# Compressed interaction network on one core: first-layer weights in ten parts, early pair products spread over the groups, last block's group 8 and final sums on VectorE

## Chip, cores, metric

One NeuronCore of a Trainium2 chip runs the whole kernel. The metric is the time of one execution on the device, in microseconds (us), as the median of several runs. Before the change it is 1266.47 us (three runs, 1264.89 to 1267.24).

## What is computed

The input x has 1024 samples, 39 fields and 16 columns (1024 x 39 x 16); with N = 1024 * 16 = 16384 rows (sample, column) every row has 39 numbers. Three layers of 128 outputs each follow one rule:

```
out = einsum('bid,bjd,ijs->bsd', x0, xk, w) + bias     # x0 is always the input
xk  = out                                              # next layer's second factor
res = concatenate([layer 1, layer 2], axis=1), summed over d
```

Layer 0 has xk = x (39 x 39 pairs, weights w0), layers 1 and 2 have xk of 128 numbers (39 x 128 pairs, weights w1 and w2). The output is the sum over the 16 columns of layers 1 and 2, 1024 x 256.

## The kernel before, in words

**Tiling.** The 16384 rows are cut into 32 chunks of 512 (`CH`), a chunk into 4 blocks of 128 rows (`BPC`), so 128 blocks. A block is worked off in 10 *groups* q of four fields (group 9 has three), which makes 40 *slots* in a chunk: slot 10 is group 0 of block 1. Below, g10 is the first group of block 1, g20 the first of block 2.

**Layer 0** (`make_pairs`, L343, and `layer0`, L422). DVE multiplies x with a shifted copy into z, in seven tiles t of up to 117 partitions; PE multiplies z with w0s into the PSUM bank o0_p, seven matmuls that add up. ACT rounds the result to the high half o0h (`split_o0`, L276), DVE makes the rest o0l (`split_low`, L356). Chunk 0 is cut into three *stages* of 128, 128 and 256 columns (`FIRST`): stage 0 feeds block 0, stage 1 block 1, stage 2 blocks 2 and 3. Stage 3 is chunk 1. z has three buffers, so a product waits for the matmul three products before.

**Layer 1** (`group`, L432). For a group PE does three matmuls of 512 columns: o0h with w1h, o0h with w1l, o0l with w1h, into one of five PSUM banks p (`RING`). w1h is w1 rounded by ACT (`high_weights`, L271), w1l is the remainder, made by DVE or POOL (`low_weights`, L157). The result of groups 1, 3, 6 and 8 (`ACT_GROUPS`) is scaled by x on ACT into tm (`scale_group`, L282) and summed by POOL (L245 to L259); the other six groups are scaled and summed by DVE in acc (`mac_group`, L365). POOL's last two steps add acc to hs (L255) and fold hs into o1t (L259). PE can begin a group only when the user of the same bank, five groups earlier, has been taken by ACT or DVE.

**Layers 1 and 2, output** (`g_sum`, L456, `copy_g`, `layer2`). PE multiplies o1t with a block-diagonal matrix xd of x and ones, ACT copies the result to gs, and after 40 blocks `layer2` multiplies gs with w2. For the last 8 blocks this is 78 matmuls at the very end (L505).

**Order of the work.** Nothing is scheduled by a program: each engine runs its own list, and semaphores join them. What goes between the groups is set by tables from slot to work. In chunk 0 ACT rounds a part of w1 ahead of each of its groups (`ACT_WEIGHTS`), DVE makes the remainder of parts 0, 2 and 4 ahead of slots 0, 4 and 7 (`DVE_WEIGHTS`), POOL that of parts 1 and 3. The seven products of stage 1 stand together ahead of slot 8 (`DVE_FIRST`), and those of stage 2 ahead of slot 18, with PE's seven matmuls behind slots 9 and 19 (`PE_FIRST`). Stage 3 goes to slots 22 to 34 (`DVE_SECOND`, `PE_SECOND`). From chunk 1 on, every chunk has the same list.

w1 comes in as five parts of 8 fields (512 KB each, `W1P`), issued by SP ahead of the x of stages 1 and 2. Group q of block 0 waits for the high and the low half of its part:

```
pe.wait_ge(w1h_ready, fields_of(q)[-1] // W1P + 1)
pe.wait_ge(w1l_ready[fields_of(q)[-1] // W1P], 1)
```

Of the kernel before, what the change touches and what calls it, by code (L numbers as in the profile page):

```python
# [543 lines left out]
```

## Time and profile before

| | |
|---|---|
| median of three runs | 1266.47 us |
| the profiled execution | 1266.72 us |
| its span, from the first to the last instruction | 1264.8 us |
| PE busy | 1228.1 us (97%) |
| DVE busy | 983.5 us (78%) |
| ACT busy | 659.8 us (52%) |
| POOL busy | 812.1 us (64%) |
| granted TensorE clock, mean | 0.995 |

The span leaves out 1.9 us of the profiled execution. Engines are named PE (TensorE matmul), PEld (its weight load), DVE (VectorE), ACT (ScalarE), POOL (GpSimd) and SP (SyncE); a q behind a name (SPq, ACTq) marks the issue of a transfer. Lines L are those of the kernel before.

### The profile page before, as it was taken

The page shows a single profiled execution, that of the slowest core. Times are in us where ns is not written, and L with a number is a line of the kernel's source. Part 1 is how long each engine was busy: PE and PEld are TensorE (multiplying, and loading weights), DVE is VectorE, ACT ScalarE, POOL GpSimd, SP SyncE. Part 2 cuts the span into 40 slices and gives each one's busy share as a digit, 9 for nine tenths or more (in the row PEclk, how much of TensorE's full clock was granted, in tenths as well). Part 3 has the DMA queues.
Part 4 walks back from the last instruction along what each step waited for, and adds up shares of the span by engine and source line. Part 5 has one row for each costly group of instructions (what it writes and reads, how often), then busy time and mean ns, then how long its engine had stood idle before and what let it go on. Part 6 is the DMA issues. An engine that isn't in the chain of part 4 may idle for free.

```text
span 1264.8 us, 18794 instructions
## 1 busy us (share of the span) xinstructions
PE 1228.1 (97%) x4884; PEld 910.1 (72%) x4884; DVE 983.5 (78%) x3223; ACT 659.8 (52%) x2219; POOL 812.1 (64%) x776
## 2 busy tenths in 40 slices
PE   4899999999999999999999999999999999999997
PEld 3677777777777777777777777777777777777776
DVE  4788888888886488888888887388888888887383
ACT  3355555555554255555555555255555555555263
POOL 3466776676766277766676766267666777677274
PEclk9999999999999999999999999999999999999998
DMA  6541112222211111112222111121112222110000
GB/s 173 187 150 54 37 39 60 61 62 61 57 54 41 39 54 54 28 55 62 62 61 62 50 55 33 48 57 46 34 60 62 62 62 58 52 52 26 11 1 3
DMA packets 63214, 72.23 MB, mean 57 GB/s; under 512 B 25975, under 2 KB 34810, under 8 KB 62851
## 3 DMA queue, kind: packets, MB, share of 16 engines
q1 hardware_dynamic: 62127, 70.05, 19.1%
q10 hardware_dynamic: 980, 0.99, 0.3%
q8 instruction: 39, 0.64, 0.2%
q14 instruction: 68, 0.56, 0.1%
HBM read 69.95 MB, written 1.05 MB: 56 GB/s over the span
## 4 chain that ended last, share of the span: by engine, by line
PE 97%; issue 1%; DVE 1%; DMA 1%; ACT 0%; POOL 0%; ACTq 0%; POOLq 0%; DVEq 0%
PE p L452 24%; PE p L453 23%; PE p L454 23%; PE o_p L429 15%; PE g_p L466 5%; PE y_p L479 5%; PE y_p L505 1%; DMA tm<-w 1%; DVE z L354 0%; DVE w1l L161 0%; ACT tm L291 0%; DVE acc L379 0%; POOL su L249 0%; ACT o0h L280 0%; DVE w0s L385 0%
## 5 line engine op out<-in xcount | busy, mean ns | idle before, releaser
L379 DVE SCALAR_TENSOR_TENSOR acc<-p,xn,acc 128x128 f32<-128x128 f32 x2688 | 741.9, 341 | 201.6 <-PE p L454 199.7
L291 ACT ACTIVATE tm<-p,xn 128x128 f32<-128x128 f32 x2048 | 584.3, 368 | 540.4 <-PE p L454 497.0
L452 PE MATMUL p<-w1h,o0h 128*128 128x512 f32 (+1 forms) x1280 | 626.1, 489 | 17.8 <-issue 11.8
L249 POOL TENSOR_TENSOR su<-su,tm 128x512 f32<-128x512 f32 x256 | 343.9, 1343 | 247.6 <-ACT tm L291 247.6
L453 PE MATMUL p<-w1l,o0h 128*128 128x512 f32 (+1 forms) x1280 | 500.9, 391 | 0.0
L454 PE MATMUL p<-w1h,o0l 128*128 128x512 f32 (+1 forms) x1280 | 500.6, 391 | 0.0
L452 PEld LDWEIGHTS p<-w1h,o0h 128*128 128x128 f32 x1280 | 241.9, 189 | 132.8 <-issue 50.6
L453 PEld LDWEIGHTS p<-w1l,o0h 128*128 128x128 f32 x1280 | 242.7, 190 | 99.1 <-issue 52.2
L454 PEld LDWEIGHTS p<-w1h,o0l 128*128 128x128 f32 x1280 | 241.7, 189 | 52.6
L245 POOL TENSOR_TENSOR su<-tm 128x512 f32<-128x512 f32 x128 | 184.5, 1442 | 135.0 <-ACT tm L291 134.5
L429 PE MATMUL o_p<-z,w0s 117*128 117x512 f32 (+4 forms) x476 | 231.8, 574 | 11.4 <-DVE z L354 11.4
L354 DVE TENSOR_TENSOR z<-xs,xa 117x512 f32<-117x512 f32 (+4 forms) x238 | 184.7, 780 | 3.3 <-PE o_p L429 2.6
L251 POOL TENSOR_TENSOR hs<-su 128x256 f32<-128x256 f32 x128 | 110.5, 863 | 10.0
L255 POOL TENSOR_TENSOR hs<-hs,acc 128x256 f32<-128x256 f32 x128 | 102.5, 801 | 18.2 <-DVE acc L379 8.7
L429 PEld LDWEIGHTS o_p<-z,w0s 117*128 117x128 f32 (+1 forms) x476 | 90.1, 195 | 32.9 <-DVE w0s L385 9.5
L466 PE MATMUL g_p<-xd,o1t 128*128 128x320 f32 x256 | 90.4, 435 | 4.2 <-POOL o1t L259 4.2
L301 ACT ACTIVATE gs<-g_p 128x320 f32<-128x320 f32 x128 | 56.9, 444 | 33.6 <-PE g_p L466 30.8
L259 POOL TENSOR_TENSOR o1t<-hs 128x128 f32<-128x128 f32 x128 | 63.5, 496 | 10.0
L479 PE MATMUL y_p<-gs,w2s 128*128 128x320 f32 x234 | 67.2, 433 | 0.0
L466 PEld LDWEIGHTS g_p<-xd,o1t 128*128 128x128 f32 x256 | 48.4, 190 | 15.8 <-POOL o1t L259 4.6
L479 PEld LDWEIGHTS y_p<-gs,w2s 128*128 128x128 f32 x234 | 44.1, 190 | 17.1 <-ACT gs L301 0.8
L379 DVE SCALAR_TENSOR_TENSOR acc<-p,xn,b1row 128x128 f32<-128x128 f32 x128 | 43.6, 341 | 11.8 <-PE p L454 11.8
(19 smaller groups left out, 132.6 us busy)
## 6 DMA issues: line engine op xcount, KB each, us to landing
xs<-xp SPq DMA_DIRECT2D x186, 234.0 KB
xa<-xq SPq DMA_DIRECT2D x31, 234.0 KB
xs<-xp SPq DMA_DIRECT2D x31, 156.0 KB
xd<-xt SPq DMA_DIRECT2D x256, 9.8 KB, 1.7
w2s<-w SPq DMA_DIRECT2D x1, 2496.0 KB, 14.3
xn<-xt SPq DMA_DIRECT2D x1, 2418.0 KB, 11.5
gs<-w SPq DMA_DIRECT2D x4, 512.0 KB, 9.2
xs<-xp SPq DMA_DIRECT2D x2, 351.0 KB
```

Source lines behind the costliest of these rows:

```text
L245: pool.tensor_tensor(su[:, :], tm[:, 0, :], tm[:, 1, :], ALU.add).then_inc(pool_done, 1)
L249: pool.tensor_tensor(su[:, :], su[:, :], tm[:, k, :], ALU.add).then_inc(pool_done, 1)
L251: pool.tensor_tensor(hs[:, :, :].rearrange("p a s -> p (a s)"), su[:, 0:2 * S], su[:, 2 * S:4 * S], ALU.add).then_inc(pool_done, 1)
L291: mul = act.activation(tm[:, k, S * j:S * j + S], p_p[g % RING][:, S * j:S * j + S], ACT.Copy, scale=xn[:, b, i:i + 1])
L354: dve.tensor_tensor(z[0:p, u % ZR, 0:e - a], xs[0:p, t, a:e], xa[0:p, c % 2, a:e], ALU.mult)\
L379: dve.scalar_tensor_tensor(out=dst, in0=src, scalar=xn[:, b, i:i + 1], in1=dst if n else b1row[:, :], op0=ALU.mult, op1=ALU.add)\
L429: pe.matmul(o0_p[:, a:e], w0s[0:p, t, :], z[0:p, u % ZR, 0:e - a], start=(t == 0), stop=(t == NT - 1))\
L452: pe.matmul(dst, high, wh, start=True, stop=False)
L453: pe.matmul(dst, high, wl, start=False, stop=False)
L454: pe.matmul(dst, low, wh, start=False, stop=True).then_inc(p_ready, 1)
L466: pe.matmul(g_p[:, 0:GB * FX], o1t[:, b % 2, :], xd[:, c % 2, k, :, :].rearrange("p b f -> p (b f)"), start=True, stop=True).then_inc(g_su ...
L479: mm = pe.matmul(y2_p[:, 0:n], w2s[:, i, :], gs[:, i, 0:n], start=(i == 0), stop=(i == F - 1))
```

## The change

1. w1 comes in ten parts of 4 fields (one group each). ACT rounds parts 0 to 2, then the first `split_o0`, then parts 3 to 5 ahead of slot 0, parts 6 and 7 ahead of slot 1, and 8 and 9 ahead of slot 3. DVE makes the low half of parts 0, 2, 4, 6 and 8, POOL of 1, 3, 5, 7 and 9.
2. SP issues the x of stage 1 ahead of part 7, and the first diagonal ahead of the small bias row. The eight transfers that put the ones into the first half of xd move from SP to ACT, ahead of ACT's first arithmetic; the bias b1 as a column is not loaded any more.
3. The sum of the two halves of w0 is made for tiles 0 and 1 first, and the first two products and matmuls go ahead before the rest of it.
4. Products of stages 1, 2 and 3 and their matmuls are spread, one to three to a slot (slots 4 to 8, 11 to 17, 28 to 34 on DVE).
5. In the last block group 8 is scaled by DVE, so POOL adds three tiles, not four, and the last two sums (`hs + acc`, and the fold to o1t) are made by DVE.

```diff
-W1P = 8
+W1P = 4
-DVE_GROUPS = tuple(q for q in range(NQ) if q not in ACT_GROUPS)
...
+def act_groups(b):
+
+    return ACT_GROUPS if b < NB - 1 else ACT_GROUPS[:-1]
...
-PE_FIRST = {(a - 1) * NQ + 9: st for st, (a, e) in enumerate(FIRST) if a}
-DVE_FIRST = {(a - 1) * NQ + 8: st for st, (a, e) in enumerate(FIRST) if a}
-FIRST_END = FIRST[-1][0] * NQ + 2
-DVE_SECOND = {FIRST_END + t: t for t in range(NT)}
-PE_SECOND = {FIRST_END + 2 + 2 * t: t for t in range(NT)}
-SPLIT_FIRST = {a * NQ: st for st, (a, e) in enumerate(FIRST) if a}
+DVE_FIRST = {4: ((1, 0),), 5: ((1, 1), (1, 2)), 6: ((1, 3),), 7: ((1, 4), (1, 5)), 8: ((1, 6),)}
+PE_FIRST = {6: ((1, 0), (1, 1), (1, 2)), 7: ((1, 3),), 8: ((1, 4), (1, 5)), 9: ((1, 6),)}
+DVE_FIRST.update({11 + t: ((2, t),) for t in range(NT)})
+PE_FIRST.update({12 + t: ((2, t),) for t in range(NT)})
+DVE_FIRST.update({28 + t: ((3, t),) for t in range(NT)})
+PE_FIRST.update({29 + t: ((3, t),) for t in range(NT)})
+SPLIT_FIRST = {10: 1, 19: 2}
...
-ACT_WEIGHTS = {1: (1,), 3: (2,), 5: (3,), 7: (4,)}
-DVE_WEIGHTS = {0: (0,), 4: (2,), 7: (4,)}
+ACT_WEIGHTS = {0: (3, 4, 5), 1: (6, 7), 3: (8, 9)}
+DVE_WEIGHTS = {2: 6, 4: 8}
...
+        def set_ones(eng, k):
+
+            eng.wait_ge(ones_set, 2)
+            with nc.allow_non_contiguous_dma(reason="single ones, once"):
+                for b in range(GB):
+                    eng.dma_start(xd[D * b:D * b + D, k, :, b, F:FX], ones[0:D, :]).then_inc(ones_in[k], 16)
...
             for q in range(NW):
+                if q == 7:
+                    load_pairs(1)
                 at = w1_part(q)
                 sp.dma_start(w1raw[:, at, :], w1[:, at, :]).then_inc(w1_in[q], 16)
-            load_pairs(1)
             load_pairs(2)
+            load_diagonal(0)
...
             sp.dma_start(xn[:, BPC:NB, :], xt[:, BPC:NB, :]).then_inc(xn_in[1], 16)
+            set_ones(sp, 1)
             load_diagonal(1)
...
-            for q in (1, 3):
+            for q in range(1, NW, 2):
                 low_weights(pool, q)
...
-                for k in (2, 3):
+                for k in range(2, len(act_groups(b))):
...
+                if b == NB - 1:
+                    break
...
             act.dma_start(b1row[:, :], b1.rearrange("(a s) -> a s", a=1).broadcast_to([128, S])).then_inc(b1_in, 16)
+            set_ones(act, 0)
...
-            high_weights(0)
-            act.wait_ge(bias_in, 48)
+            for q in range(3):
+                high_weights(q)
+            act.wait_ge(bias_in, 32)
             split_o0(0)
...
+            pair_weights(0, 2, R3)
+            make_pairs(0, 0)
+            make_pairs(0, 1)
+            pair_weights(2, NT - 1, R3)
+            pair_weights(NT - 1, NT, rows_of(NT - 1))
+            for t in range(2, NT):
                 make_pairs(0, t)
+            for q in (0, 2):
+                low_weights(dve, q)
+            dve.wait_ge(bias_in, 32)
             split_low(0)
+            low_weights(dve, 4)
...
+            dve.wait_ge(pool_done, (NB - 1) * POOL_OPS + 3)
+            dve.wait_ge(mac_done, (NB - 1) * ND + len(dve_fields(NB - 1)))
+            dve.tensor_tensor(hs[:, :, :], hs[:, :, :], acc[:, (NB - 1) % 2, :, :], ALU.add).then_inc(last_ready, 1)
+            dve.wait_ge(last_ready, 1)
+            dve.wait_ge(g_summed, NB - 2)
+            dve.tensor_tensor(o1t[:, (NB - 1) % 2, :], hs[:, 0, :], hs[:, 1, :], ALU.add).then_inc(last_ready, 1)
...
+                if b == NB - 1:
+                    pe.wait_ge(last_ready, 2)
+                else:
+                    pe.wait_ge(pool_done, (b + 1) * POOL_OPS)
```

ACT's list from its last issue of a transfer on to the end of block 0, before (w1h is the rounded w1, gs the buffer in which w1 arrives, tm a scaled group):

```order
L274 ACT_TABLE_LOAD
L274 ACTIVATE w1h<-gs 128x1024
L280 ACTIVATE o0h<-o_p,bias 128x128
L274 ACTIVATE w1h<-gs 128x1024
L291 ACTIVATE tm<-p,xn 128x128 x4
L274 ACTIVATE w1h<-gs 128x1024
L291 ACTIVATE tm<-p,xn 128x128 x4
L274 ACTIVATE w1h<-gs 128x1024
L291 ACTIVATE tm<-p,xn 128x128 x4
L274 ACTIVATE w1h<-gs 128x896
L291 ACTIVATE tm<-p,xn 128x128 x4
L280 ACTIVATE o0h<-o_p,bias 128x128
```

And in the changed kernel, with the transfers of the ones ahead:

```order
L178 DMA xd<-ones 16x4x1 x8
L293 ACT_TABLE_LOAD
L293 ACTIVATE w1h<-gs 128x512 x3
L299 ACTIVATE o0h<-o_p,bias 128x128
L293 ACTIVATE w1h<-gs 128x512 x5
L310 ACTIVATE tm<-p,xn 128x128 x4
L293 ACTIVATE w1h<-gs 128x512
L293 ACTIVATE w1h<-gs 128x384
L310 ACTIVATE tm<-p,xn 128x128 x12
L299 ACTIVATE o0h<-o_p,bias 128x128
```

Eight of the ten parts now stand ahead of ACT's first scaled group, and all of them ahead of its second.

DVE's list in block 0, from its last low half of w1 on, before:

```order
L161 TENSOR_TENSOR w1l<-gs,w1h 128x896
L379 SCALAR_TENSOR_TENSOR acc<-p,xn,acc 128x128 x4
L354 TENSOR_TENSOR z<-xs,xa 117x128 x6
L354 TENSOR_TENSOR z<-xs,xa 78x128
L379 SCALAR_TENSOR_TENSOR acc<-p,xn,acc 128x128 x3
L361 SCALAR_TENSOR_TENSOR o0l<-o_p,bias,o0h 128x128
```

And now, again from the last low half of w1 on:

```order
L170 TENSOR_TENSOR w1l<-gs,w1h 128x512
L374 TENSOR_TENSOR z<-xs,xa 117x128
L399 SCALAR_TENSOR_TENSOR acc<-p,xn,acc 128x128 x4
L374 TENSOR_TENSOR z<-xs,xa 117x128 x2
L399 SCALAR_TENSOR_TENSOR acc<-p,xn,acc 128x128 x4
L374 TENSOR_TENSOR z<-xs,xa 117x128 x3
L399 SCALAR_TENSOR_TENSOR acc<-p,xn,acc 128x128 x4
L374 TENSOR_TENSOR z<-xs,xa 78x128
L399 SCALAR_TENSOR_TENSOR acc<-p,xn,acc 128x128 x3
L381 SCALAR_TENSOR_TENSOR o0l<-o_p,bias,o0h 128x128
```

The seven products z of stage 1 have moved from one piece behind group 7 to places ahead of groups 4, 5, 7 and 9.

DVE's end of the list in the changed kernel, where before the row of y2t stood right behind the accumulations:

```order
L399 SCALAR_TENSOR_TENSOR acc<-p,xn,acc 128x128 x25
L442 TENSOR_TENSOR hs<-hs,acc 128x256
L445 TENSOR_TENSOR o1t<-hs 128x128
L448 SCALAR_TENSOR_TENSOR y2t<-b2row,y_p 64x128
```

The two sums on hs were POOL's last two instructions.

## Rows read from the trace of the kernel before

**Rows 1.** Waits between 80 and 1235 us: engine and line waited, total us, times, longest us
```profile
PE p L452 <- issue: 7.4, 30, 0.2
```

**Rows 2.** Timeline of PE: start us, busy us, engine, line, operation, count, idle before
```profile
9.56 3.33 PE L429 MATMUL o_p<-z,w0s 117*128 117x128 f32 x14 [9.56 <-DVE z L354]
15.12 0.77 PE L452 MATMUL p<-w1h,o0h 128*128 128x512 f32 x1 [2.24 <-DVE w1l L161]
...
16.54 0.63 PE L452 MATMUL p<-w1h,o0h 128*128 128x512 f32 x1
16.97 0.63 PE L453 MATMUL p<-w1l,o0h 128*128 128x512 f32 x1
...
22.52 0.40 PE L452 MATMUL p<-w1h,o0h 128*128 128x512 f32 x1
22.76 0.40 PE L453 MATMUL p<-w1l,o0h 128*128 128x512 f32 x1
...
35.90 0.47 PE L452 MATMUL p<-w1h,o0h 128*128 128x512 f32 x1 [0.89 <-ACT o0h L280]
...
45.53 1.56 PE L429 MATMUL o_p<-z,w0s 117*128 117x256 f32 x6 [0.47 <-DVE z L354]
...
51.17 0.47 PE L452 MATMUL p<-w1h,o0h 128*128 128x512 f32 x1 [1.13 <-ACT o0h L280]
```

**Rows 3.** A stretch, clock low: busy us (count) of PE, PEld, DVE, ACT, POOL, granted clock, DMA share, GB/s
```profile
36.00:40.00 4.00, 4.00 (x11) 3.16 (x12) 1.39 (x5) 1.14 (x4) 0.54 (x2) 0.57 0.00 2
```

**Rows 4.** Timeline of ACT, from its first arithmetic on
```profile
4.41 1.28 ACT L274 ACT_TABLE_LOAD   x1 [4.41 <-issue]
10.84 1.06 ACT L274 ACTIVATE w1h<-gs 128x1024 fp32r<-128x1024 f32 x1 [5.15 <-DMA gs<-w]
12.99 0.37 ACT L280 ACTIVATE o0h<-o_p,bias 128x128 fp32r<-128x128 f32 x1 [1.09 <-PE o_p L429]
...
18.12 1.14 ACT L291 ACTIVATE tm<-p,xn 128x128 f32<-128x128 f32 x4 [3.82 <-PE p L454]
```

**Rows 5.** Timeline of DVE, in chunk 0
```profile
8.05 1.16 DVE L385 TENSOR_TENSOR w0s<-w0s,tm 117x768 f32<-117x768 f32 x2 [8.05 <-DMA tm<-w]
...
13.81 1.22 DVE L161 TENSOR_TENSOR w1l<-gs,w1h 128x1024 fp32r<-128x1024 f32 x1
...
44.37 4.71 DVE L354 TENSOR_TENSOR z<-xs,xa 117x256 f32<-117x256 f32 x7
```

**Rows 6.** Timeline of POOL, its two low halves of w1
```profile
14.38 2.87 POOL L161 TENSOR_TENSOR w1l<-gs,w1h 128x1024 fp32r<-128x1024 f32 x1 [11.38 <-ACT w1h L274]
22.26 2.36 POOL L161 TENSOR_TENSOR w1l<-gs,w1h 128x1024 fp32r<-128x1024 f32 x1 [5.02 <-ACT w1h L274]
```

**Rows 7.** Issues: ns shortest/median/longest, first and last start; last w1 part's KB, landing us; ones
```profile
L206 SPq DMA_DIRECT2D gs<-w x5: 408/1992/3523, 2.2 to 10.7; - x5
...
gs<-w SPq DMA_DIRECT2D x1, 448.0 KB, 7.1
...
18.37 10.30 SPq L214 DMA_DIRECT2D xd<-ones  x16
```

**Rows 8.** Timeline of the end, all engines
```profile
1244.59 1.29 POOL L249 TENSOR_TENSOR su<-su,tm 128x512 f32<-128x512 f32 x1 [0.71 <-ACT tm L291]
...
1245.78 0.87 DVE L379 SCALAR_TENSOR_TENSOR acc<-p,xn,acc 128x128 f32<-128x128 f32 x3 [0.63 <-PE p L454]
...
1248.66 0.72 POOL L255 TENSOR_TENSOR hs<-hs,acc 128x256 f32<-128x256 f32 x1
...
1249.97 1.43 PE L466 MATMUL g_p<-xd,o1t 128*128 128x320 f32 x2 [4.23 <-POOL o1t L259]
...
1251.93 10.16 PE L505 MATMUL y_p<-w2s,gs 128*64 128x128 f32 x78 [0.53 <-ACT gs L301]
```

**Rows 9.** Stretches of the end: the same columns as in rows 3
```profile
1248.00:1249.90 1.90, 0.00 (x0) 0.00 (x0) 0.00 (x0) 0.00 (x0) 1.74 (x3) 0.52 0.00 0
1254.00:1255.00 1.00, 1.00 (x7) 1.00 (x6) 0.00 (x0) 0.00 (x0) 0.00 (x0) 0.55 0.00 0
```

More of the change, by code:

```diff
@@ L37, in fields_of, with dve_fields @@
     return range(4 * q, min(4 * q + 4, F))
-DVE_FIELDS = [i for q in DVE_GROUPS for i in fields_of(q)]
-ND = len(DVE_FIELDS)
+def act_groups(b):
+    return ACT_GROUPS if b < NB - 1 else ACT_GROUPS[:-1]
+def dve_fields(b):
+    return [i for q in range(NQ) if q not in act_groups(b) for i in fields_of(q)]
+ND = len(dve_fields(0))
 PE_PAIRS = {9 + 4 * t: t for t in range(NT)}
@@ L140, in cin_kernel @@
         w2_in, w0_in, bias_in, b1_in, b2_in = sem("w2_in"), sem("w0_in"), sem("bias_in"), sem("b1_in"), sem("b2_in")
-        tail_ready = sem("tail_ready")
-        ones_in, xn_in = sem("ones_in"), [sem(f"xn_in{k}") for k in range(2)]
+        tail_ready, last_ready = sem("tail_ready"), sem("last_ready")
+        ones_in, xn_in = [sem(f"ones_in{k}") for k in range(2)], [sem(f"xn_in{k}") for k in range(2)]
         xa_in = [sem(f"xa_in{k}") for k in range(2)]
@@ L186, in load_diagonal @@
             def load_diagonal(c):
+                if c == 0:
+                    sp.wait_ge(ones_set, 2)
                 if c >= 2:
@@ L265, in _ @@
             with nc.allow_non_contiguous_dma(reason="short bias columns"):
-                for k, b in enumerate((b0, b1, b2)):
+                for k, b in ((0, b0), (2, b2)):
                     act.dma_start(bias[:, k:k + 1], b.rearrange("(s a) -> s a", a=1)).then_inc(bias_in, 16)
@@ L325, in _ @@
                         split_o0(SPLIT_FIRST[slot])
-                    if slot in ACT_WEIGHTS and c == 0:
+                    if c == 0 and slot in ACT_WEIGHTS:
                         for k in ACT_WEIGHTS[slot]:
@@ L383, in _, with pair_weights @@
             dve.wait_ge(w0_in, 32)
-            for a, b, p in ((0, NT - 1, R3), (NT - 1, NT, rows_of(NT - 1))):
-                dve.tensor_tensor(w0s[0:p, a:b, :], w0s[0:p, a:b, :], w0b[0:p, a:b, :], ALU.add).then_inc(w0_ready, 1)
-            for t in range(NT):
+            def pair_weights(a, e, p):
+                dve.tensor_tensor(w0s[0:p, a:e, :], w0s[0:p, a:e, :], w0b[0:p, a:e, :], ALU.add).then_inc(w0_ready, 1)
+            pair_weights(0, 2, R3)
[4 more added lines that the diff above has]
+            for t in range(2, NT):
                 make_pairs(0, t)
-            dve.wait_ge(bias_in, 48)
+            for q in (0, 2):
+                low_weights(dve, q)
+            dve.wait_ge(bias_in, 32)
             split_low(0)
+            low_weights(dve, 4)
             dve.tensor_scalar(b2x[:, :], bias[:, 2:3], float(D), None, ALU.mult).then_inc(b2_ready, 1)
@@ L398, in _ @@
                         if slot in DVE_WEIGHTS:
-                            for k in DVE_WEIGHTS[slot]:
-                                low_weights(dve, k)
-                        if slot in DVE_FIRST:
-                            for t in range(NT):
-                                make_pairs(DVE_FIRST[slot], t)
+                            low_weights(dve, DVE_WEIGHTS[slot])
+                        for st, t in DVE_FIRST.get(slot, ()):
+                            make_pairs(st, t)
                         if slot in SPLIT_FIRST:
                             split_low(SPLIT_FIRST[slot])
-                        if slot in DVE_SECOND:
-                            make_pairs(LEAD + 1, DVE_SECOND[slot])
                     elif slot in DVE_PAIRS and c + 1 < NCH:
@@ L442, in group @@
                     user = g - RING
-                    if user % NQ in ACT_GROUPS:
+                    if user % NQ in act_groups(user // NQ):
                         pe.wait_ge(t_ready, taken(user))
@@ L490, in _ @@
                         layer2(ENDS.index(c * BPC), PE_LAYER2[slot])
-                    if c == 0 and slot in PE_SECOND:
-                        layer0(LEAD + 1, PE_SECOND[slot])
-                    elif c and slot in PE_PAIRS and c + 1 < NCH:
+                    if c and slot in PE_PAIRS and c + 1 < NCH:
                         layer0(LEAD + c + 1, PE_PAIRS[slot])
                     group(b, q)
-                    if c == 0 and slot in PE_FIRST:
-                        for t in range(NT):
-                            layer0(PE_FIRST[slot], t)
+                    if c == 0:
+                        for st, t in PE_FIRST.get(slot, ()):
+                            layer0(st, t)
                     if q == PE_G and b:
```

26 lines of the change are left out of this document (10 added, 16 removed).

## Prediction

> **What bounds the kernel now.** I read first the waits of the long middle. In the 1155 us from 80 to 1235 us PE waits 7.4 us between its matmuls, in 30 pieces [rows 1]: there the kernel is PE's own work, and the change touches none of it, since from chunk 1 on every engine's list is the same. So the only places are the start, where PE fills late and with gaps, and the end, where PE waits for the last sum. Then I read PE's timeline of the start [rows 2]: first matmul at 9.56 us, g0 at 15.12, g10 at 35.90, g20 at 51.17. The reader is to see two things in it. A stretch of ten groups costs 7.0 us at full clock (matmuls of 512 columns start 0.235 us apart at 22.5 us, so 0.70 us a group, and a bit less for group 9), and seven matmul pairs of stage 1 add some 1.5; g0 to g10 took 20.8. And the clock is half as fast in places: 0.43 us apart at 16.5 us, and a granted clock of 0.57 of full between 36 and 40 us [rows 3], that is 1.2 GHz (against 2.4) for 3.4 us of these 4, which loses 1.7 us of work. The end is read last: the last product waits 4.23 us [rows 8].
>
> The sum below is made against the profiled execution, 1266.72 us, whose span is 1264.8; it lies 0.25 us above the median. About 0.2%, or 2.5 us, is what a measurement here can tell from no change.
>
> **The start up to g0.** DVE has w0 at 8.05 us [rows 5]. It now adds 256 columns of it instead of 896 before its first product; 1.16 us for 896 makes about 0.4, so PE starts near 8.9 and not 9.56. Seven pairs at the slow clock took 3.33 [rows 2], plus a short wait for the second piece of w0: PE is done near 12.3, against 12.9. ACT: the eight transfers of ones stand ahead of its table load. SP issued 16 of the same in 10.30 us [rows 7], 0.64 each; eight make 5.2. One bias transfer less saves 0.5, so the table load goes from 4.41 [rows 4] to about 9.0, and ACT is free at 10.3. The first 512 KB of w1 were in at 10.84 [rows 4], the last at 10.7 + 7.1 = 17.8 [rows 7], so a part of 256 KB follows every 0.9 us (the last is 7 us behind, over 3.9 of the 512 KB parts: 1.8 us each). ACT's first rounding thus starts at 10.3 instead of 10.84, the transfer in front costs nothing while it is hidden by w1's arrival, and without that cover it would cost the 5.2. A rounding of 512 columns takes between half of 1.06 and all of it; I take 0.6. Part 2 lands near 11.8, so o0h follows at 12.5 and is done at 12.9. DVE makes the low half of part 2 in front of o0l; 0.6 us each (half of 1.22 [rows 5]), and it ends at 13.2 or, if it must wait for POOL, at 13.6. o0l then makes **g0 start at 13.6 to 14.0**, against 15.12.
>
> **From g0 to g10.** g0 to g2 run at the slow clock, 1.28 each, as g0 to g2 did [rows 2]; g3 to g5 at 0.70. That brings PE to 19.9. g6 needs ACT to have scaled group 1, and this stands behind part 7 in ACT's list. Part 7 now arrives behind the x of stage 1, 448 KB or 1.6 us of the same flow: 10.84 + 6 * 0.92 + 1.6 = 17.9. Rounding 0.6 and scaling 1.14 [rows 4] give 19.7. So g6 is just not late. ACT's parts 8 and 9 are rounded by 20.9, which is all of w1. DVE, though, waits for part 8 (20.3) with the product of stage 1 and the accumulation of group 4 queued behind it: low half until 21.0, first product at 21.0, then four accumulations (0.27 each, three in 0.87 [rows 8]), two products, four accumulations and so on. PE sits behind these products: stage 1's matmuls at 21.4 and 22.6 to 23.1, g7 at 23.1, g8 at 24.4, g9 at 25.5, the last of stage 1 at 26.3, then ACT scales group 8 until 26.5, o0h 0.37, o0l 0.35. **g10 at 27.7**, if products and low halves cost what they cost alone.
>
> They do not. POOL's low half of 1024 columns took 2.87 us when it began beside DVE's (14.38 within 13.81 to 15.03) and 2.36 when alone [rows 5, 6]: 0.5 more. And seven products of 256 columns took 4.71 us beside POOL's sums [rows 5], 0.67 each, where 896 columns of a like operation took 1.16. POOL is busy with low halves until 22.3 and with sums of 1.3 each [rows 8] to 27, all beside DVE's products. From these rows 0.5 to 1.3 us are lost for each two or three meetings; I take 1.3 us on the chain, between 0 (none meets) and 3.5 (all seven products pay the 0.5). The Trainium skill, page SBUF — State Buffer, section Who interferes with whom, says that a VectorE instruction with two SBUF inputs and a GpSimd one that reads SBUF lock each other out for the whole instruction. The two POOL rows agree in kind: 0.51 us of delay where 0.65 of DVE's instruction was left. By that page a product issued behind a low half of POOL could wait 1.2 us, and g10 would come 1.3 us later than without it, which is what I took from the rows.
>
> The clock: between 20.6 and 26.3 PE stands behind DVE time and again, with gaps of up to 1 us. Before the change the 1.2 GHz of 36 to 40 us [rows 3] followed such a stretch of small matmuls with waits. One such fall loses at most 1.7 us; I take 0.9. **g10 at 29.9**, 6.0 earlier than 35.90.
>
> **From g10 to g20** the old kernel took 15.27 us [rows 2]. The low clock of 1.7 goes, if PE stays busy. The seven products of stage 2 stood alone with 4.71 us, PE's own share of them being 7 * 0.52 = 3.6 (1.56 for three pairs, [rows 2]); spread over slots 11 to 17 they leave 1.1 less. The last matmul of stage 2 comes only one group before g20, so ACT's scaled group (1.14), o0h and o0l (0.5 each) still make PE wait some 1.4, as the 1.13 of before [rows 2]. Products beside POOL cost 0.3 more. 15.3 - 1.7 - 1.1 + 0.3 = 12.8: **g20 at 42.7**, 8.5 us earlier than 51.17.
>
> **Behind g20.** Stage 3's products move from slots 22 to 28 to slots 28 to 34, and with them the issues on SP of chunk 2's x, which each wait for one of these. Work is the same, nothing in it was late. Eight issues of ones for the other half stand on SP behind the big x transfer (5 us, hidden: the first user is 20 us off). I cost all this at 0; without its cover of some 5 us, chunk 1's first product would be late.
>
> **The end.** Group 8 on DVE is four accumulations more, 1.1 us. DVE was idle for 0.63 until 1245.78 [rows 8], so its seven last run from 1245.3 to 1247.2. POOL's last sum of tm ends at 1245.88 [rows 8], and its half sum (about 0.75, as the 0.72 of its like) at 1246.65: DVE is last. Its two sums: the first of 256 columns between a third of 1.16 and 0.67, I take 0.4, the second 0.3, with 0.2 for handing over. PE starts at 1248.1 against 1249.97, **1.9 us** (1.4 to 2.1). The clock had fallen by 1249.9 (0.52, [rows 9]) and came back at 1254.9; that took 0.7 of the 1.43 and half of 3.0 us, 2.2 in all [rows 8, 9]. PE still idles 2.4 us, so I expect it to fall but later; between 0 and 2.2, I take **0.7**, nearer the row as it is.
>
> Sum: 8.5 + 1.9 + 0.7 = 11.1 us. 1266.7 - 11.1 = 1255.6; on the median's scale 1255.4, and I say **1255.5**.
>
> **Rivals.**
> - *Best case*: no meeting with POOL, no low clock after 18 us, a warm end. g10 at 27.7, g20 at 39.9 (12.2 later): 11.3 + 1.9 + 1.5 = 14.7, 1252. For it: g6 is fed in time. Against: rows 6. Chance 0.22.
> - *Weak case*: the products spread into blocks 0 and 1 make DVE the bound. DVE needs 23 accumulations of 0.27 and 7 products of 0.67 in block 1, 10.9 us with no wait, as much as PE. With 2 us lost there, and two more falls of the clock at 1.7 each, 11.1 - 5.4 = 5.7, 1261. Chance 0.18.
> - *Slower*: ACT's eight issues. When the queue was full of w1, SP's issues took up to 3.52 us [rows 7]. If ACT's own queue fills likewise, ACT is free at 3.9 + 8 * 3.52 + 1.28 = 33.3 in place of 10.3; 3.3 of it are covered by part 7's arrival, so g10 and all behind come 19.7 later: 1255.5 + 19.7 = 1275. It decides the sign above 2.4 us an issue ((3.3 + 11.1) / 8 over the 0.6). Against: ACT gave out seven transfers by 4.41 [rows 4], 0.6 each, beside the same w1. Chance 0.03.
> - *Nothing gained*: each part of w1 pays its own start, and five more parts at 2 us cancel it. The Trainium skill, page DMA: Bandwidth & Descriptors, section Anatomy of one DMA, gives each transfer a fixed cost of about 2 us. What these rows show is that the parts overlap: 7.1 us from issue to landing, at a distance of 1.8. Time 1265.5, chance 0.03.
>
> **Numbers.** The forecast as it stands has 0.54. Its own bounds are 1253.5 to 1258. The range reaches to both neighbours, 1251 to 1260. Slower by over 0.2%: 0.03; within: 0.03; faster: 0.94.
>
> **What would show it.** Right: g0 at 13.6 to 14.0, g10 near 30, g20 near 43, ACT's part 7 waiting for its transfer near 18, DVE's low half of part 8 near 20.4; from g20 on the distance to the old trace constant at 8 to 9 us; the last product 14.1 to 14.8 us ahead of the span's end. Wrong: a table load after 10 us, chunk 1 starting with a wait for a transfer, or g6 waiting over 1 us.

## The result

The changed kernel takes 1256.82 us (median of six runs, 1256.24 to 1257.83), the kernel before 1266.48 beside it (six runs, 1264.89 to 1267.42). The ratio is 0.9926 with a 95% interval from 0.9913 to 0.9939: faster by 9.4 us. A second measurement of the same changed kernel gave 0.9927 [0.9914, 0.9939]. The profiled execution took 1256.97 us, with a span of 1255.2 (1264.8 before). PE is busy for 1223.4 us (97%), DVE for 971.1, ACT for 661.8, POOL for 818.2.

### The profile page after: what moved, and what is told of

Its sections match the earlier page's. It is cut to its first block, busy times and chain, and to the rows that moved or that the text cites. A ratio compares the mean times of both kernels' runs of the same rounds, so it can differ in the third digit from the quotient of the medians.

```text
span 1255.2 us, 18816 instructions
## 1 busy us (share of the span) xinstructions
PE 1223.4 (97%) x4884; PEld 907.0 (72%) x4884; DVE 971.1 (77%) x3232; ACT 661.8 (53%) x2220; POOL 818.2 (65%) x776
## 3 DMA queue, kind: packets, MB, share of 16 engines
HBM read 69.95 MB, written 1.05 MB: 57 GB/s over the span
## 4 chain that ended last, share of the span: by engine, by line
PE 96%; issue 1%; SPq 1%; DVE 1%; DMA 0%; ACT 0%; DVEq 0%; ACTq 0%
PE p L483 24%; PE p L484 23%; PE p L485 23%; PE o_p L460 15%; PE g_p L500 5%; PE y_p L513 5%; PE y_p L537 1%; SPq L226 1%; DMA gs<-w 0%; DVE acc L399 0%; DVE z L374 0%; ACT tm L310 0%; SPq L194 0%; SPq L192 0%; SPq L193 0%
## 5 line engine op out<-in xcount | busy, mean ns | idle before, releaser
L483 PE MATMUL p<-w1h,o0h 128*128 128x512 f32 (+1 forms) x1280 | 626.9, 490 | 14.2 <-issue 8.7
L264 POOL TENSOR_TENSOR su<-su,tm 128x512 f32<-128x512 f32 x255 | 352.6, 1383 | 249.0 <-ACT tm L310 248.9
L485 PE MATMUL p<-w1h,o0l 128*128 128x512 f32 (+1 forms) x1280 | 499.5, 390 | 0.0
L483 PEld LDWEIGHTS p<-w1h,o0h 128*128 128x128 f32 x1280 | 241.1, 188 | 127.9 <-issue 49.0
L485 PEld LDWEIGHTS p<-w1h,o0l 128*128 128x128 f32 x1280 | 241.1, 188 | 52.4
L260 POOL TENSOR_TENSOR su<-tm 128x512 f32<-128x512 f32 x128 | 181.4, 1417 | 126.3 <-ACT tm L310 126.0
L460 PE MATMUL o_p<-z,w0s 117*128 117x512 f32 (+4 forms) x476 | 233.8, 576 | 12.0 <-DVE z L374 11.9
L374 DVE TENSOR_TENSOR z<-xs,xa 117x512 f32<-117x512 f32 (+4 forms) x238 | 167.8, 709 | 1.2 <-DMA xs<-xp 0.5
L460 PEld LDWEIGHTS o_p<-z,w0s 117*128 117x128 f32 (+1 forms) x476 | 91.2, 197 | 34.2 <-DVE w0s L405 9.3
L267 POOL TENSOR_TENSOR hs<-su 128x256 f32<-128x256 f32 x128 | 105.3, 823 | 10.0
L277 POOL TENSOR_TENSOR o1t<-hs 128x128 f32<-128x128 f32 x127 | 68.8, 542 | 10.0
L381 DVE SCALAR_TENSOR_TENSOR o0l<-o_p,bias,o0h 128x512 fp32r<-128x512 f32 (+2 forms) x34 | 24.5, 720 | 37.0 <-ACT o0h L299 37.0
```

Of the source, the lines that this page charges most:

```text
L260: pool.tensor_tensor(su[:, :], tm[:, 0, :], tm[:, 1, :], ALU.add).then_inc(pool_done, 1)
L264: pool.tensor_tensor(su[:, :], su[:, :], tm[:, k, :], ALU.add).then_inc(pool_done, 1)
L267: pool.tensor_tensor(hs[:, :, :].rearrange("p a s -> p (a s)"), su[:, 0:2 * S], su[:, 2 * S:4 * S], ALU.add).then_inc(pool_done, 1)
L374: dve.tensor_tensor(z[0:p, u % ZR, 0:e - a], xs[0:p, t, a:e], xa[0:p, c % 2, a:e], ALU.mult)\
L460: pe.matmul(o0_p[:, a:e], w0s[0:p, t, :], z[0:p, u % ZR, 0:e - a], start=(t == 0), stop=(t == NT - 1))\
L483: pe.matmul(dst, high, wh, start=True, stop=False)
```

## The profile after, and where the 9.6 us of span came from

Timeline of PE at the start, kernel after (start us, busy us, engine, line, operation, count, idle before; L483 to L485 are a group, L460 is layer 0):

```profile
9.03 3.67 PE L460 MATMUL o_p<-z,w0s 117*128 117x128 f32 x14 [9.03 <-DVE z L374]
14.43 0.47 PE L483 MATMUL p<-w1h,o0h 128*128 128x512 f32 x1 [1.74 <-DVE o0l L381]
14.74 0.39 PE L484 MATMUL p<-w1l,o0h 128*128 128x512 f32 x1
14.97 0.40 PE L485 MATMUL p<-w1h,o0l 128*128 128x512 f32 x1
...
20.39 0.47 PE L483 MATMUL p<-w1h,o0h 128*128 128x512 f32 x1 [1.50 <-ACT tm L310]
...
22.54 0.59 PE L460 MATMUL o_p<-z,w0s 117*128 117x128 f32 x2 [1.21 <-DVE z L374]
23.82 1.22 PE L460 MATMUL o_p<-z,w0s 117*128 117x128 f32 x4 [0.69 <-DVE z L374]
...
25.26 0.63 PE L484 MATMUL p<-w1l,o0h 128*128 128x512 f32 x1
25.69 0.63 PE L485 MATMUL p<-w1h,o0l 128*128 128x512 f32 x1
...
31.06 0.47 PE L483 MATMUL p<-w1h,o0h 128*128 128x512 f32 x1 [1.04 <-ACT o0h L299]
```

The five rows with a bracket from 14.43 on are the waits to read: g0, g6, the first two pieces of stage 1, and g10. Matmuls start 0.23 us apart behind g0, and 0.43 apart at 25.3. Stretches of PE (length, busy us, count, granted clock, DMA share, GB/s) say the same:

```profile
20.00:24.00 4.00, 1.71 (x6) 0.85 0.76 212
24.00:28.00 4.00, 4.00 (x13) 0.50 0.16 57
28.00:32.00 4.00, 2.96 (x14) 0.80 0.00 0
36.00:40.00 4.00, 4.00 (x19) 1.00 0.69 207
```

So one fall to 1.2 GHz lies in stage 1, where PE waits for products one by one, and the 36 to 40 us of [rows 3] are at full clock now. Who is late for g6 is read from ACT (the same columns):

```profile
9.30 1.28 ACT L293 ACT_TABLE_LOAD   x1 [9.30 <-issue]
10.59 1.15 ACT L293 ACTIVATE w1h<-gs 128x512 fp32r<-128x512 f32 x2
...
18.58 0.63 ACT L293 ACTIVATE w1h<-gs 128x512 fp32r<-128x512 f32 x1 [2.40 <-DMA gs<-w]
19.11 1.13 ACT L310 ACTIVATE tm<-p,xn 128x128 f32<-128x128 f32 x4
```

ACT waits 2.40 us for part 7, and the scaling of group 1, on which g6 waits, stands behind it. Then DVE, and POOL beside it:

```profile
11.67 0.68 DVE L170 TENSOR_TENSOR w1l<-gs,w1h 128x512 fp32r<-128x512 f32 x1
12.84 1.18 DVE L170 TENSOR_TENSOR w1l<-gs,w1h 128x512 fp32r<-128x512 f32 x1 [0.49 <-ACT w1h L293]
...
20.80 0.69 DVE L170 TENSOR_TENSOR w1l<-gs,w1h 128x512 fp32r<-128x512 f32 x1 [2.17 <-ACT w1h L293]
21.40 1.08 DVE L374 TENSOR_TENSOR z<-xs,xa 117x128 f32<-117x128 f32 x1
22.41 1.11 DVE L399 SCALAR_TENSOR_TENSOR acc<-p,xn,acc 128x128 f32<-128x128 f32 x4
...
24.92 0.73 DVE L374 TENSOR_TENSOR z<-xs,xa 117x128 f32<-117x128 f32 x3
...
47.32 3.24 DVE L399 SCALAR_TENSOR_TENSOR acc<-p,xn,acc 128x128 f32<-128x128 f32 x12 [0.27 <-PE p L485]
50.48 1.97 DVE L374 TENSOR_TENSOR z<-xs,xa 117x512 f32<-117x512 f32 x2
```

```profile
11.82 1.66 POOL L170 TENSOR_TENSOR w1l<-gs,w1h 128x512 fp32r<-128x512 f32 x1 [8.83 <-ACT w1h L293]
...
19.29 1.26 POOL L170 TENSOR_TENSOR w1l<-gs,w1h 128x512 fp32r<-128x512 f32 x1 [2.25 <-ACT w1h L293]
21.25 1.09 POOL L170 TENSOR_TENSOR w1l<-gs,w1h 128x384 fp32r<-128x384 f32 x1 [0.70 <-ACT w1h L293]
22.30 1.31 POOL L260 TENSOR_TENSOR su<-tm 128x512 f32<-128x512 f32 x1
```

A low half on DVE takes 0.68 us alone and 1.18 when POOL's began first; POOL's takes 1.26 alone and 1.66 when DVE's began first. The first product of stage 1 was issued at 21.40 while POOL ran until 22.34, and ended at 22.48: 1.08 us, where the three products at 24.92 took 0.73 together. The Trainium skill, page SBUF — State Buffer, section Who interferes with whom, says that the one that issues second waits until the first is done, and that a DVE instruction with at most one SBUF input, outside its two-port modes, does not contend. These rows agree with both: the product ends 0.14 us behind POOL, and the accumulations, which read the matmul's result from PSUM, took their usual 0.27 each beside POOL's sum at 22.30.

The end, all engines:

```profile
1239.71 0.34 PE L485 MATMUL p<-w1h,o0l 128*128 128x384 f32 x1
1240.55 0.73 POOL L267 TENSOR_TENSOR hs<-su 128x256 f32<-128x256 f32 x1
1241.56 0.42 DVE L442 TENSOR_TENSOR hs<-hs,acc 128x256 f32<-128x256 f32 x1
1242.02 0.29 DVE L445 TENSOR_TENSOR o1t<-hs 128x128 f32<-128x128 f32 x1
1242.37 0.81 PE L500 MATMUL g_p<-xd,o1t 128*128 128x320 f32 x2 [2.32 <-DVE o1t L445]
...
1243.70 8.73 PE L537 MATMUL y_p<-w2s,gs 128*64 128x128 f32 x78 [0.53 <-ACT gs L320]
```

Against [rows 8], the wait of the last product is 2.32 in place of 4.23, the product itself 0.81 in place of 1.43, and the 78 matmuls 8.73 in place of 10.16.

| stretch | before | after | earlier by |
|---|---|---|---|
| start to g10 | 35.90 | 31.06 | 4.84 |
| g10 to g20 | 15.27 | 12.47 | 2.80 |
| g20 to g40 (blocks 2 and 3 of chunk 0) | 21.21 | 22.26 | -1.05 |
| g40 to the last group | 1173.02 | 1173.92 | -0.90 |
| wait of the last product | 4.23 | 2.32 | 1.91 |
| last product and the 78 matmuls | 1.43, 10.16 | 0.81, 8.73 | 2.05 |

The sum is 9.65, the span's 9.6. Both minus signs were forecast as 0.

## The experiments

All ratios are to the kernel before, measured on the same chip, with 95% intervals.

**Taking the change apart.** Each of these runs undoes or isolates one part.

*The end alone*, put on the kernel before: item 5 of the change and nothing else (the lines shown are a cut; DVE's two sums stand as in the change above).

```diff
+    return ACT_GROUPS if b < NB - 1 else ACT_GROUPS[:-1]
...
-                pe.wait_ge(pool_done, (b + 1) * POOL_OPS)
+                if b == NB - 1:
+                    pe.wait_ge(last_ready, 2)
+                else:
+                    pe.wait_ge(pool_done, (b + 1) * POOL_OPS)
```

> The old kernel with part 5 of the change alone (group 8 of the last block and the last two sums on DVE). My theory: the last product comes 1.9 us earlier (idle 4.2 to 2.3 us) and, because PE idles less, its clock does not fall there, which is worth up to 2.2 us more (the 78 last matmuls in about 8.7 us, not 10.2). So about 4.0 us faster than before, 1262.5. Rival: the warm end of the changed kernel was luck of where it fell in time, not owed to the shorter wait; then this run keeps the 1.4 us pair of products and the 10.2 us, and gains 1.9 us alone, 1264.6.

Ratio 0.9979 [0.9970, 0.9989] over 12 runs: 2.7 us (1.4 to 3.8). That is between the theory's 4.0, which the interval leaves out, and the rival's 1.9. In its profile the product waits 2.32 and takes 1.12, and the 78 matmuls take 9.75: the wait fell as expected, and the clock did not stay full. *The start alone* is the changed kernel with item 5 taken out:

```diff
-    return ACT_GROUPS if b < NB - 1 else ACT_GROUPS[:-1]
+    return ACT_GROUPS
```

> The changed kernel without part 5. My theory: it loses what the other run gains, 4.0 us, so 1260.8, with an idle of 4.2 us ahead of the last product and the clock at half for some 5 us at the end. Rival (luck): 1.9 us lost, 1258.7, with the clock full at the end.

Ratio 0.9945 [0.9931, 0.9959]: 7.0 us, 2.4 less than the changed kernel, again between the theory's 4.0 and the rival's 1.9. The two parts add up (2.7 + 7.0 = 9.7 against 9.4). This profile also holds something that the start of the changed kernel does not, seen on PE:

```profile
14.79 0.77 PE L475 MATMUL p<-w1h,o0h 128*128 128x512 f32 x1 [1.73 <-ACT w1h L291]
15.36 0.63 PE L476 MATMUL p<-w1l,o0h 128*128 128x512 f32 x1
15.79 0.63 PE L477 MATMUL p<-w1h,o0l 128*128 128x512 f32 x1
...
22.82 0.49 PE L452 MATMUL o_p<-z,w0s 117*128 117x128 f32 x2 [0.68 <-DVE z L372]
24.09 0.71 PE L452 MATMUL o_p<-z,w0s 117*128 117x128 f32 x4 [0.79 <-DVE z L372]
...
29.02 0.47 PE L475 MATMUL p<-w1h,o0h 128*128 128x512 f32 x1 [1.04 <-ACT o0h L297]
```

The same work with the same kinds of waits runs at full clock from 19.6 to 46 us, and g10 starts 6.20 us behind the first matmul of stage 1, in place of 8.52 (22.54 to 31.06). Ahead of 19.6 the clock was low: matmuls of 512 columns start 0.43 us apart from 15.36 on. The column of the granted clock does not show it:

```profile
12.00:16.00 4.00, 2.27 (x9) 1.00 1.09 263
```

It reads 1.00 in every profile here up to the first change that the trace records, so at the start the distance between matmuls has to be read, and a mean clock leaves this first stretch out.

*Stage 3 at its old slots*, everything else as changed:

```diff
-DVE_FIRST.update({28 + t: ((3, t),) for t in range(NT)})
-PE_FIRST.update({29 + t: ((3, t),) for t in range(NT)})
+DVE_FIRST.update({22 + t: ((3, t),) for t in range(NT)})
+PE_FIRST.update({23 + 2 * t: ((3, t),) for t in range(NT)})
```

> The changed kernel with the products of stage 3 back in slots 22 to 28 on DVE and their matmuls in every second slot from 24 on, as before. Theory: the 1.0 us that the changed kernel loses between g20 and chunk 1 (22.3 against 21.2 us) is owed to this move: the first product of stage 3 makes PE wait 0.74 us at its start, behind DVE's group 9 and beside POOL's sums. Undone, g20 to chunk 1 takes 21.2 again and the time falls by 1.0 us to 1255.8. Rival: the loss is owed to POOL and DVE being later against PE in blocks 1 and 2, whatever the place of stage 3; then the time stays within 0.4 us of 1256.8.

Ratio 0.9917 [0.9900, 0.9933]. g20 to g40 takes 21.22 us (42.84 to 64.06), the 21.21 of before. In the changed kernel PE stood at the first product of stage 3:

```profile
50.83 0.33 PE L485 MATMUL p<-w1h,o0l 128*128 128x384 f32 x1
51.90 1.12 PE L460 MATMUL o_p<-z,w0s 117*128 117x512 f32 x2 [0.74 <-DVE z L374]
52.47 0.79 PE L483 MATMUL p<-w1h,o0h 128*128 128x512 f32 x1
```

DVE began it only at 50.48, behind twelve accumulations (the last two rows of DVE above), and PE asks for it one slot later; two products took 1.97 there. The product starts 1.07 us behind the matmul ahead of it in place of some 0.17, and the next group follows 0.11 later than behind other products of this size (0.57 for 0.46): 1.0 of the 1.05. Being late is only a part of the reason. With the old slots a product of this size took 0.68 where DVE issued it ahead of POOL's instruction (at 44.85), and from 50.48 that would end at 51.16, just when PE comes free. But POOL's sum had begun at 50.01 and ran until 51.30, and the product was issued behind it. No run moves that sum alone, so this part is read from the rows and not tested. With the old slots no such wait is in the profile, and g20 to g40 takes 21.2 us in all three profiles with the old slots and 22.2 to 22.3 in the eight with the new ones and w1 in ten parts. The ratio alone, 1.1 us better than the changed kernel's, would not show it, as its interval covers it.

*Five parts of w1*. This is more than the size of the parts: the x of stage 1 goes behind all of w1 again, ACT rounds one part and not three ahead of `split_o0`, and DVE makes o0l ahead of its first low half (not in the lines shown). The rest is as changed:

```diff
-W1P = 4
+W1P = 8
...
-ACT_WEIGHTS = {0: (3, 4, 5), 1: (6, 7), 3: (8, 9)}
-DVE_WEIGHTS = {2: 6, 4: 8}
+ACT_WEIGHTS = {1: (1,), 3: (2,), 5: (3,), 7: (4,)}
+DVE_WEIGHTS = {4: 2, 7: 4}
```

> The changed kernel with w1 in five parts again, ACT rounding one ahead of slots 1, 3, 5 and 7, DVE making the low halves of 0, 2 and 4, and the x of stage 1 behind all of w1; ones, spread products and the end stay changed. Theory: the ten parts with their early rounding carry most of the start; g6 to g8 wait for ACT's rounding behind its scaled groups as before (g8 near 29 us), so g10 comes near 34 and the time rises by 3 to 4 us to 1260. Rival: the spread of stage 1's products carries it; then the time rises by under 1 us.

Ratio 0.9948 [0.9933, 0.9962], 2.8 us worse. g0 is at 15.95 (14.43), g10 at 34.88 (31.06), g20 at 47.58 (43.53): the ten parts, with the order that they allow, carry some 4 us of the 7.6 by this trace. It is that of the slowest of six executions, 1.8 us above their median, so the 2.8 of the ratio are the better measure.

*Products of stages 1 and 2 in one piece*, ten parts kept (to be compared with the second measurement of the changed kernel, 0.9927):

```diff
-DVE_FIRST = {4: ((1, 0),), 5: ((1, 1), (1, 2)), 6: ((1, 3),), 7: ((1, 4), (1, 5)), 8: ((1, 6),)}
+DVE_FIRST = {8: tuple((1, t) for t in range(NT)), 18: tuple((2, t) for t in range(NT))}
...
-SPLIT_FIRST = {10: 1, 19: 2}
+SPLIT_FIRST = {10: 1, 20: 2}
```

> The changed kernel with the seven products of stage 1 together ahead of slot 8 and those of stage 2 together ahead of slot 18 again, PE's seven matmuls behind slots 9 and 19; ten parts and all else stay changed. Theory (from the prediction's terms): stage 2 in one piece costs 1.1 us more, and stage 1 in one piece some 1 to 2, as PE stands 2 to 3 us behind seven products and then waits for o0h; 2 to 3 us slower than the changed kernel, near 1259.5. Rival: DVE and PE are late for other reasons in block 0, and g10 comes at the same time; then 1 us slower.

Ratio 0.9948 [0.9936, 0.9960], 2.6 us worse. g10 at 30.41 is no later than in the changed kernel, but g10 to g20 takes 16.10 us in place of 12.47. So what the spreading gains comes behind g10; for stage 1 nothing is seen at g10 itself, where the theory gave it 1 to 2 us. PE is at the low clock from 29 to 35 us of it (5.11 us busy in 6.00, granted clock 0.50), some 3 us; how much of that is the spreading's own and how much this execution's, one profile doesn't tell, and the 2.6 us of the ratio are the better measure.

**The transfers and the order around part 7.** These runs ask what sets g0 and g6.

*Ones on SP*, so that ACT issues none of them:

```diff
-            set_ones(act, 0)
...
             load_pairs(2)
+            set_ones(sp, 0)
             load_diagonal(0)
```

> The changed kernel with the first eight transfers of ones back on SP, ahead of the first diagonal. Theory: ACT's table load comes at 4.0 instead of 9.3 us, its first rounding starts when part 0 is in (near 10 us) instead of 10.6, but o0h still waits for part 2 (12.2), so g0 moves by under 0.3 us and the time by under 0.3 us. Rival: the 5.3 us of issues are on the path (ACT's table load ends at 10.58, just ahead of the first rounding), and without them g0 comes 0.6 us or more earlier and the time falls as much.

Ratio 0.9919 [0.9906, 0.9933], no difference from the 0.9926 with them on ACT that the intervals would show. ACT's first rounding starts when its transfer is in, not when the issues are over:

```profile
10.05 0.63 ACT L293 ACTIVATE w1h<-gs 128x512 fp32r<-128x512 f32 x1 [4.78 <-DMA gs<-w]
```

That is 0.5 us earlier, and g0 is at 14.45 all the same. Now o0h waits for PE's result of stage 0 and not for part 2, and starts at 12.82 (12.80 in the changed kernel); DVE's low half of part 2, held up by POOL's of part 1 (11.68 to 13.50), ends at 14.04 (14.02), with o0l behind it. The issues (5.28 us on ACT for eight) are hidden.

*x of stage 1 behind w1*, as in the kernel before:

```diff
-                if q == 7:
-                    load_pairs(1)
...
+            load_pairs(1)
             load_pairs(2)
```

> The changed kernel with the x of stage 1 issued behind all ten parts of w1. Theory: part 7 lands 1.6 to 2.4 us earlier (near 16.5 instead of 18.5), g6 does not wait its 1.50 us for ACT's scaled group 1, DVE's low half of part 8 comes 1.5 to 2 us earlier, and all behind it; the x of stage 1 lands near 20, about when its first product is due. 1.0 to 2.0 us faster, 1255.3. Rival: the x of stage 1 is then late for its first product by as much as was won, and the time stays.

Ratio 0.9920 [0.9907, 0.9934]: no difference. Part 7 is rounded at 17.32 and g6 starts without a wait, but DVE now stands for x:

```profile
21.83 1.08 DVE L373 TENSOR_TENSOR z<-xs,xa 117x128 f32<-117x128 f32 x1 [1.16 <-DMA xs<-xp]
```

and g10 is at 30.61. The wait has moved, as the rival said. *o0l ahead of the low half of part 2*:

```diff
-            for q in (0, 2):
-                low_weights(dve, q)
+            low_weights(dve, 0)
             dve.wait_ge(bias_in, 32)
             split_low(0)
+            low_weights(dve, 2)
             low_weights(dve, 4)
```

> The changed kernel with o0l of stage 0 ahead of DVE's low half of part 2, not behind it. In the changed kernel that low half took 1.18 us beside POOL's (0.68 for the one before it), ended at 13.95 after o0h was ready at 13.17, and g0 started at 14.43. Theory: g0 starts at 13.6 to 13.8, 0.6 to 0.8 us earlier; but g6 waits for part 7 in any case, so the time does not move by more than 0.3 us. Rival: the clock, which was full at 14.43, is still low at 13.7, and g0 to g2 cost up to 1.7 us more; hidden too in front of g6's wait, or a loss of up to 1 us.

Ratio 0.9929 [0.9916, 0.9941]. g0 is at 14.27, only 0.16 earlier, but o0h was 0.48 later in this execution (13.28 for 12.80): from o0h's start to g0 it is 0.99 us in place of 1.63. So the edit took 0.6 us off, as expected. The profile puts g0's wait down to ACT's w1h; that part is not group 0's, and what g0 waited for is o0l, done at 14.12. In this profile w1 came 1.4 us later (part 7 rounded at 19.99), so its g6 (21.80) and g10 (32.09) say nothing of the edit; the ratio says that nothing is gained. *Group 1 scaled ahead of part 7*:

```diff
-ACT_WEIGHTS = {0: (3, 4, 5), 1: (6, 7), 3: (8, 9)}
+ACT_WEIGHTS = {0: (3, 4, 5), 1: (6,), 2: (7,), 4: (8, 9)}
```

> The changed kernel with ACT scaling group 1 ahead of rounding part 7 (and part 7 ahead of group 2's slot, parts 8 and 9 behind the scaling of group 3). Theory: g6 no longer waits 1.50 us for ACT; g7 and the low half of part 8, and with it stage 1's products, wait for part 7's landing at 18.6 and for the rounding of part 8, which now stands behind the scaling of group 3 (1.1 us). So g6 earlier by 1.5 and the products later by 0 to 1: the time within 0.8 us of 1256.8. Rival: the wait of g6 is itself on the path, and the time falls by its 1.5 us.

Ratio 0.9921 [0.9907, 0.9934]. g6 no longer waits, but part 8's low half starts at 22.00, the first product at 22.61, and g10 at 31.52. Here too w1 came late (part 7 rounded at 19.78, behind a wait of 0.63 for its transfer), so these times are not the edit's alone. Three edits took away the 1.50 us of g6 or a part of g0's wait, and none moved the time by more than the measurement can tell. The profiles suggest why: the last transfers of w1 and x set the next wait in turn. No run brings them earlier, so this stays a reading.

**The clock, by giving PE work where it waits.** Here stand the changed kernel once more, and two versions with stage 3 at its old slots and matmuls added whose results nothing uses.

> The changed kernel itself, on the same chip and in the same rounds as the three below. Every theory: within 1 us of 1256.8, with the stretches of low clock in other places than in its first profile.

Ratio 0.9927 [0.9914, 0.9939], median 1259.00. That is 2.2 us above the expected time; the kernel before is higher by 1.6 there too (1268.06), so ratios are what can be compared. The second version adds ten matmuls at the end:

```diff
+            def fill(dst, n):
+
+                for _ in range(n):
+                    pe.matmul(dst[:, :], o0h[:, 0, 0:128], w1h[:, 0:4, :].rearrange("p i s -> p (i s)"), start=True,
+                              stop=True)
...
+            fill(o0_p, 8)
             g_sum(NB - 1)
+            fill(o0_p, 2)
```

> Stage 3 back in its old slots, and ten more matmuls of 512 columns at the end, whose result nobody reads: eight between the last group and the last product, two behind it, in time in which PE waits. They take 8 * 0.235 = 1.9 of the 2.3 us of waiting and 0.5 of the 0.95. Theory (the clock at the end falls or not by where the wait lies in time, and costs up to 1.7 us when it does): the clock stays full, the 78 last matmuls take 8.7 us in every execution, and the kernel is 1.0 us (stage 3) and 0.5 to 1 us (clock) faster than the changed one. Rival: the last product comes later by the pair of fillers still running, and nothing is won at the end beside the 1.0 of stage 3.

Ratio 0.9911 [0.9897, 0.9925], median 1255.57. In its profile the 78 matmuls take 8.73 and PE waits 0.45 for o1t. It is 0.8 us below the run with stage 3 alone by the ratios, less than the intervals can tell, and two of its five executions still had a mean clock of 0.997. The third adds six more matmuls at the first two pieces of stage 1:

```diff
+                            if st == 1 and t < 2:
+                                fill(g_p, 4 - 2 * t)
                             layer0(st, t)
```

> The kernel before this one in the list, and six more matmuls of 512 columns in block 0, whose result nobody reads: four ahead of stage 1's first matmul (PE waits 1.2 us there for DVE's product), two ahead of its second (0.7 us). Theory: the low clock that began there in the profiles (22.9 to 29.6 us, about 2.4 us of work lost; 1.7 in others) does not come, and another 1 to 2 us is won. Rival: PE is bound by DVE's products in this stretch, so a full clock only makes it wait more, and less than 0.5 us is won.

Ratio 0.9903 [0.9891, 0.9915], median 1254.89. PE of this version (L520 is the added work):

```profile
22.22 1.10 PE L520 MATMUL g_p<-w1h,o0h 128*128 128x512 f32 x4
23.62 0.49 PE L460 MATMUL o_p<-z,w0s 117*128 117x128 f32 x2 [0.31 <-DVE z L374]
23.87 0.70 PE L520 MATMUL g_p<-w1h,o0h 128*128 128x512 f32 x2
24.91 0.71 PE L460 MATMUL o_p<-z,w0s 117*128 117x128 f32 x4 [0.34 <-DVE z L374]
...
29.83 0.47 PE L483 MATMUL p<-w1h,o0h 128*128 128x512 f32 x1 [1.04 <-ACT o0h L299]
...
1240.27 0.81 PE L500 MATMUL g_p<-xd,o1t 128*128 128x320 f32 x2 [0.45 <-DVE o1t L445]
1240.67 0.87 PE L520 MATMUL o_p<-w1h,o0h 128*128 128x512 f32 x2
1241.60 8.73 PE L547 MATMUL y_p<-w2s,gs 128*64 128x128 f32 x78
```

From 16.98 us on no stretch is at the low clock, although w1 came late here too (part 7 rounded at 19.64, g6 at 21.44); g0 and g1 ahead of it still have their matmuls 0.43 us apart. Four of its five executions were granted a mean clock of 1.000 and the fifth 0.999; of the six of the changed kernel beside it five had 0.997 and one 0.999, and of the first six two had 0.997 and four 0.999. It is the best version, 0.24% or 3.0 us below the changed kernel by the ratios, of which stage 3's old slots are 1.05 by the traces. The single steps are smaller than their intervals (0.0016 for stage 3 and the end together, 0.0008, or 1.0 us, for the start, of which 1 to 2 were expected).

## Why the prediction was right, and where its terms missed

It said 1255.5, and 1256.82 was measured. Of its 11.1 us of span 9.6 came: 7.6 of the 8.5 up to g20, the 1.9 of the last wait as it stood, 2.05 of clock at the end for 0.7, and -1.95 in stretches that it costed at 0.

Of the signs that it named for being wrong, one came: g6 waited 1.50 us, over the 1 us named. Of those for being right, g0 at 13.6 to 14.0, a distance of 8 to 9 us to the old trace from g20 on (it fell from 7.6 to 5.7) and the last product 14.1 to 14.8 us ahead of the end (12.8) did not.

- **g0**: 14.43, for 13.6 to 14.0. Part 2 was rounded at 12.18 instead of 11.8, and DVE's low half of it took 1.18, so o0l ended at 14.3.
- **g0 to g2 at the slow clock**: not in this profile (0.23 us apart from 14.74 on), but so in the start-alone run (its g0 took 0.77, not 0.47) and others. This made good for the late g0: six groups took 4.3 us instead of 6, and g6 then waited 1.50 for part 7, rounded at 18.58 and not 17.9. Part 6 was on time (15.54 for 15.4); the x of stage 1 between them took 2.1 and not 1.6. "Just not late" was wrong by 0.5: g6 at 20.39 for 19.9.
- **First matmul of stage 1**: 22.54 for 21.4, of which 0.5 is the late part 8 (20.80 for 20.3) and the rest the product behind POOL's low half. That meeting cost some 0.8 (1.08 for the 0.28 that the one product at 27.40 took); the 1.3 for contention was too much, as the products behind the first met no low half, and POOL's sums only in their last 0.2 us.
- **First matmul of stage 1 to g10**: forecast 6.3 at full clock (21.4 to 27.7). The three profiles with no low clock there have 6.20, 6.20 and 6.21. Its chain of waits was right. The clock's price was not: I took 0.9, at most 1.7, for one fall, and it cost 2.3 here. In the six other profiles with w1 in ten parts, stage 1 spread and a low clock there, the stretch took 7.43 to 8.13, so 1.2 to 1.9 more. The bound of 1.7 came from one row of another stretch.
- **g10 to g20**: 12.47 for 12.8. The low clock was gone and the products hid, as said.
- **Behind g20, the step that failed**: "Work is the same, nothing in it was late." Moving stage 3 by six slots cost 1.05 us, since the first product now stands directly ahead of its user, behind twelve accumulations and beside POOL's sum. The stage 3 run shows that the move costs it.
- **g40 to the last group, also costed at 0**: the 0.90 us are some 0.3 at the start of every ninth chunk, three times (PE waits 0.54, 0.53 and 0.53 there and 0.25 at the others). There ACT takes up a group that PE has ended 0.39 us late instead of 0.09, and o0h, o0l and PE follow. The chunk at 173.80 is a good one, the next one late (ACT's scaling ahead of each, and PE's first matmul of the chunk):

```profile
171.19 1.14 ACT L310 ACTIVATE tm<-p,xn 128x128 f32<-128x128 f32 x4 [0.96 <-PE p L485]
...
173.80 0.47 PE L483 MATMUL p<-w1h,o0h 128*128 128x512 f32 x1 [0.25 <-issue]
...
207.59 1.14 ACT L310 ACTIVATE tm<-p,xn 128x128 f32<-128x128 f32 x4 [1.25 <-PE p L485]
...
210.20 0.47 PE L483 MATMUL p<-w1h,o0h 128*128 128x512 f32 x1 [0.54 <-issue]
```

  The matmul that the scaling waits for ended at 171.10 and at 207.20. The same chunks are late in all versions with ACT's list as changed, but other chunks, again nine apart, in the version with five parts and in that with the ones on SP; none in the kernel before or with the end alone. So the place seems to follow ACT's list of instructions. What holds ACT back stays open.
- **The end**: o1t was made by DVE in 0.42 and 0.29, with the wait 1.91 shorter, as worked out. The clock gave 2.05 in this profile for the 0.7 taken. That is luck of one execution: of the nine profiles of the changed kernel and its variants with the new end and no added matmuls there, three have the 78 matmuls in 8.73, six in 10.4. Their mean of 9.84, with the product's 0.81, makes 0.94 against [rows 8]. The term was sound on average, and the end alone was worth 2.7 us against the 2.6 of the two terms.
- **Rivals**: DVE did not become the bound (from g10 to g20 PE waits for a product once, 0.27 us, and DVE is busy for 77% of the span). ACT's eight issues took 0.66 each and were hidden. Parts of w1 did overlap: parts 5 and 6 were rounded at 14.67 and 15.54, 0.87 us apart, so no start of 2 us was paid for each. The section Anatomy of one DMA of the Trainium skill's page DMA: Bandwidth & Descriptors, which this rival names, is on transfers issued by GpSimd, and those of w1 are issued by SP. The best case (g10 at 27.7, 1252) did not come; the version with fillers was nearest, with g10 at 29.83 and 1254.89.

That the error came out as small as 1.3 us is partly that misses cancelled: -1.95 behind g20 and 2.3 of clock for 0.9 in the start, against full clock at g0 and 1.35 more at the end.
